# First steps of a fused cross-attention and ternary feed-forward kernel: packed small operands, another order of loads and of VectorE work, and constant matmuls at the start

### What is the reference?

```python
# x, ctx: (8, 256, 512) f32
def attention(input1, input2):                 # input1 = layernorm(x), input2 = ctx
    theta_x = einsum('ld,bdt->btl', theta_w, input2) + theta_b
    phi_x   = einsum('ld,bdt->blt', phi_w, input1) + phi_b[:, None]
    p       = softmax(einsum('btl,bls->bts', theta_x, phi_x))
    g_x     = einsum('ld,bdt->btl', g_w, input1) + g_b
    t_x     = einsum('bts,bsl->blt', p, g_x)
    h       = relu((t_x - mu) * rsqrt(var + eps) * gamma + beta)   # mu, var over (l, t)
    return einsum('ol,blt->bot', out_w, h) + out_b[None, :, None] + input2
def bitlinear(x, w):                           # w: ternary by its mean |w|; x: 8 bit by its row's max
    ...
def ffn(x):                                    # w1, w2: (2048, 512), w3: (512, 2048)
    return bitlinear(silu(bitlinear(x, w1)) * bitlinear(x, w2), w3)
x = x + tanh(g_xattn) * attention(layernorm(x), ctx)
x = x + tanh(g_ffn) * ffn(layernorm(x))
```

### What was edited?

Theta's weights, the biases and the gates come as one load (`pack_a`, ScalarE's queue), phi's and g's weights as a second (`pack_b`, SyncE's queue, behind the context of batch 0), gamma, beta and the output weights as a third (`pack_c`). Packing is done on the host; a row of a pack is contiguous. The two halves of batch 0's x come as two loads, and its statistics, root and normalisation go half by half. TensorE runs 14 matmuls of a 128 x 128 constant before the first projection; GpSimd fills that constant first. In the order of loads `c` of batch 2 and `x` of batch 3 move up among the pieces of the second weight matrix. On VectorE `x_norm(1)` moves ahead of batch 0's row maxima, `residual(0)` behind them, the absolute sums of the first weight matrix from the end of batch 0 into batch 1, and there are three of them in place of two; ScalarE has one fewer.

```diff
@@ SyncE
-            load_x(0)
+            sp.dma_start(x2[:, 0:T], x_v[0][:, 0]).then_inc(xa_loaded, 16)
+            sp.dma_start(x2[:, T:2 * T], x_v[0][:, 1]).then_inc(x_loaded[0], 16)
             load_c(0)
+            sp.dma_start(pb[:, :], pack_b).then_inc(pb_loaded, 16)
             load_x(1)
             load_c(1)
             load_weight(0, 0)
...
             load_weight(0, 3)
-            for dst, src in ((gam[:, :], gamma), (bet[:, :], beta), (out_w[:, :], out_wt)):
-                sp.dma_start(dst, src).then_inc(consts_loaded, 16)
+            sp.dma_start(pc[:, :], pack_c).then_inc(pc_loaded, 16)
+            load_c(2)
             load_weight(1, 0)
+            load_x(3)
             load_weight(1, 1)
-            load_c(2)
             load_weight(1, 2)
             load_weight(1, 3)
-            load_x(3)
             load_c(3)
@@ GpSimd
+            G.memset(avg[:, :], 1.0 / P).then_inc(ident_made, 1)
             G.memset(ident[:, :], 0.0).then_inc(ident_made, 1)
             G.memset(identb[:, :], 0.0).then_inc(ident_made, 1)
-            G.memset(avg[:, :], 1.0 / P).then_inc(ident_made, 1)
...
+            def x_root_first():
+
+                for o in range(DH):
+                    pool.wait_ge(xvar_ready, o + 1)
+                    link.inc(G.tensor_scalar(xve[:, o:o + 1], xmv[:, o, 1:2], LN_EPS, 1.0, ALU.add, ALU.mult))
+                    link.wait(pool)
+                    power(xrs[:, o:o + 1], xve[:, o:o + 1]).then_inc(xrstd_ready, 1)
...
-            x_root(0)
+            x_root_first()
             gated_context(0)
             x_root(1)
@@ ScalarE
-            load_projection(theta_w, theta_wt, theta_w_loaded)
-            act.dma_start(biases[:, :], biases_in).then_inc(small_loaded, 16)
-            act.dma_start(gates[:, :], gates_in.rearrange("(a n) -> a n", a=1).to_broadcast([P, 2]))\
-                .then_inc(small_loaded, 16)
-            load_projection(phi_w, phi_wt, phi_w_loaded)
-            load_projection(g_w, g_wt, g_w_loaded)
-            act.wait_ge(small_loaded, 16 * NSMALL)
-            A.activation(tg[:, :], gates[:, :], ACT.Tanh).then_inc(gates_ready, 1)
+            act.dma_start(pa[:, :], pack_a).then_inc(pa_loaded, 16)
+            act.wait_ge(pa_loaded, 16)
+            A.activation(tg[:, :], gates, ACT.Tanh).then_inc(gates_ready, 1)
...
-                1: (None, (M, 0, 2), (M, 0, 3), (M, 0, 4), (M, 0, 5), (M, 0, 6), (M, 0, 7)),
+                1: (None, (M, 0, 3), None, (M, 0, 4), (M, 0, 5), (M, 0, 6), (M, 0, 7)),
@@ VectorE
             def x_stats(b, o):
+                if b == 0:
+                    dve.wait_ge((xa_loaded, x_loaded[0])[o], 16)
+                    link.inc(V.bn_stats(xst[:, o], x_tile(o)))
+                    link.wait(dve)
+                    V.bn_aggr(xmv[:, o], xst[:, o]).then_inc(xvar_ready, 1)
+                    return
...
                 low_part(i, ph, b_ph, 1, ph_ready, phl_ready)
+                if i == 1:
+                    weight_abs(0)
...
+                if i == 0:
+                    x_norm(1)
                 row_max(i, 0)
                 if i >= 2:
                     tx_var(i - 2)
-                residual(i)
+                if i >= 1:
+                    residual(i)
                 row_max(i, 1)
                 if i == 6:
                     prep_max(0, 0)
                 if i >= 2:
                     tx_norm(i - 2)
+                if i == 1:
+                    weight_abs(1)
                 row_max(i, 2)
-                if i + 1 < B:
+                if 1 <= i < B - 1:
                     x_norm(i + 1)
                 row_max(i, 3)
                 if i == 0:
-                    weight_abs(0)
-                    weight_abs(1)
+                    residual(0)
+                elif i == 1:
+                    weight_abs(2)
@@ TensorE
+            pe.wait_ge(ident_made, 1)
+            for _ in range(14):
+                mm(b_st[:, 0:P], avg[:, :], avg[:, :], start=True, stop=True)
             for i in range(B):
                 theta(i)
```

More of the change, by code:

```diff
@@ L32, in wait, with gated_cross_attention_bitffn @@
         eng.wait_ge(self.sem, self.n)
-def gated_cross_attention_bitffn(nc, x, ctx_in, gates_in, biases_in, theta_wt, phi_wt, g_wt, gamma, beta, out_wt, w1t, w2t, w3t,
-                                 out):
+def gated_cross_attention_bitffn(nc, x, ctx_in, pack_a, pack_b, pack_c, w1t, w2t, w3t, out):
     B, D, T = x.shape
-    L = theta_wt.shape[1]
+    L = pack_b.shape[1] // 4
     FF = w1t.shape[1]
@@ L80, in gated_cross_attention_bitffn @@
         hn = sb("hn", [P, T])
[L81 to L88, removed]
+        pa = sb("pa", [P, D + 5 + DH])
+        pb = sb("pb", [P, 2 * D])
+        pc = sb("pc", [P, 2 * T + D])
+        theta_w = pa[:, 0:D].rearrange("p (h l) -> p h l", h=DH)
+        biases = pa[:, D:D + 3 + DH]
+        gates = pa[:, D + 3 + DH:D + 5 + DH]
+        phi_w = pb[:, 0:D].rearrange("p (h l) -> p h l", h=DH)
+        g_w = pb[:, D:2 * D].rearrange("p (h l) -> p h l", h=DH)
+        gam, bet, out_w = pc[:, 0:T], pc[:, T:2 * T], pc[:, 2 * T:2 * T + D]
         tg = sb("tg", [P, 2])
@@ L145, in up_banks @@
             return (pair0, pair2, pair1)[(n - 8) % 3]
-        (consts_loaded, theta_w_loaded, phi_w_loaded, g_w_loaded, small_loaded, ident_made, gates_ready, xvar_ready, xrstd_ready, xn_ready, cb_made,
+        (pa_loaded, pb_loaded, pc_loaded, xa_loaded, ident_made, gates_ready, xvar_ready, xrstd_ready, xn_ready, cb_made,
          xc_made, proj_done, th_ready, ph_ready, g_ready, thl_ready, phl_ready, sc_done, smax_ready, exp_done, rsum_ready,
@@ L151, in gated_cross_attention_bitffn @@
          wq_done) = [sem(n) for n in (
-            "consts_loaded", "theta_w_loaded", "phi_w_loaded", "g_w_loaded", "small_loaded", "ident_made", "gates_ready", "xvar_ready",
+            "pa_loaded", "pb_loaded", "pc_loaded", "xa_loaded", "ident_made", "gates_ready", "xvar_ready",
             "xrstd_ready", "xn_ready", "cb_made", "xc_made", "proj_done", "th_ready", "ph_ready", "g_ready", "thl_ready",
@@ L172, in gated_cross_attention_bitffn @@
         dve_chain, pool_chain = sem("dve_chain"), sem("pool_chain")
-        NSMALL, NCONST = 2, 3
         block = ctx.enter_context(nc.Block())
@@ L285, in x_root @@
                 pool.wait_ge(xvar_ready, 2 * i + 2)
-                if i >= 1:
-                    pool.wait_ge(xn_ready, 2 * i)
+                pool.wait_ge(xn_ready, 2 * i)
                 link.inc(G.tensor_scalar(xve[:, :], xmv[:, :, 1], LN_EPS, 1.0, ALU.add, ALU.mult))
@@ L418, in _ @@
             A = nc.scalar
-            def load_projection(dst, src, loaded):
-                act.dma_start(dst[:, :, :], src.rearrange("(h p) l -> p h l", p=P)).then_inc(loaded, 16)
-            load_projection(theta_w, theta_wt, theta_w_loaded)
-            act.dma_start(biases[:, :], biases_in).then_inc(small_loaded, 16)
-            act.dma_start(gates[:, :], gates_in.rearrange("(a n) -> a n", a=1).to_broadcast([P, 2]))\
-                .then_inc(small_loaded, 16)
-            load_projection(phi_w, phi_wt, phi_w_loaded)
-            load_projection(g_w, g_wt, g_w_loaded)
-            act.wait_ge(small_loaded, 16 * NSMALL)
-            A.activation(tg[:, :], gates[:, :], ACT.Tanh).then_inc(gates_ready, 1)
+            act.dma_start(pa[:, :], pack_a).then_inc(pa_loaded, 16)
+            act.wait_ge(pa_loaded, 16)
+            A.activation(tg[:, :], gates, ACT.Tanh).then_inc(gates_ready, 1)
             def weight_abs(k, p):
-                if p % 2 == 0:
+                if p % 2 == 0 or (k, p) == (0, 3):
                     act.wait_ge(w_loaded[k % 2][p // 2], 16 * (k // 2 + 1))
@@ L599, in x_stats @@
                     link.wait(dve)
-                    if b >= 1:
-                        dve.wait_ge(xrstd_ready, b)
+                    dve.wait_ge(xrstd_ready, b + 1)
                     for k in range(DH):
@@ L606, in x_norm @@
                 dve.wait_ge(xvar_ready, 2 * b + 2)
-                dve.wait_ge(xrstd_ready, b + 1)
                 if b >= 1:
+                    dve.wait_ge(xrstd_ready, b + 2)
                     dve.wait_ge(proj_done, 3 * b)
                 for o in range(DH):
+                    if b == 0:
+                        dve.wait_ge(xrstd_ready, o + 1)
                     V.tensor_scalar(xn[:, o], x_tile(2 * b + o), xmv[:, o, 0:1], xrs[:, o:o + 1], ALU.subtract, ALU.mult)\
@@ L676, in weight_part @@
             def weight_part(k):
-                dve.wait_ge(wabs_done, 8 * k + 6)
+                dve.wait_ge(wabs_done, 8 * k + 5)
                 link.wait(dve)
@@ L760, in _ @@
                     dve.wait_ge(gates_ready, 1)
-                    dve.wait_ge(consts_loaded, 16 * NCONST)
+                    dve.wait_ge(pc_loaded, 16)
                 if i in (2, 4, 7):
@@ L897, in theta @@
                 if i == 0:
-                    pe.wait_ge(theta_w_loaded, 16)
+                    pe.wait_ge(pa_loaded, 16)
                 elif i == 1:
```

(23 more changed lines are left out.)

### What does the profiler show before the change?

One profiled execution on the slowest core, in us unless ns is written; L12 is line 12 of the kernel. 1 busy time (PEld: TensorE's weight loads), 2 busy tenths in 40 slices (PEclk: granted clock), 3 DMA queues, 4 the chain that ended last, 5 costly groups with the idle time before them and its releaser, 6 DMA issues.

```text
span 320.0 us, 4356 instructions
## 1 busy us (share of the span) xinstructions
PE 299.1 (93%) x1334; PEld 157.5 (49%) x1334; DVE 238.6 (75%) x514; ACT 197.3 (62%) x345; POOL 195.1 (61%) x295
## 2 busy tenths in 40 slices
PE   1787999999999999999988999999999999999994
PEld 1165565657575757554333344444444444444442
DVE  2366586879696979578779878798777976867582
ACT  1148898978989874857774573644736456445431
POOL 2306094958494827866619877788667686665520
PEclk9998999999999999999999999999999999999999
DMA  6999905353502001001031445434284334451242
GB/s 194 398 415 415 393 26 197 134 197 131 197 2 67 0 1 35 0 0 36 0 66 23 78 99 131 99 68 106 58 133 98 63 77 93 86 144 31 69 98 98
DMA packets 51606, 36.45 MB, mean 114 GB/s; under 512 B 41216, under 2 KB 42112, under 8 KB 50560
## 3 DMA queue, kind: packets, MB, share of 16 engines
q1 hardware_dynamic: 50480, 35.79, 38.3%
q10 hardware_dynamic: 1104, 0.40, 0.5%
HBM read 22.02 MB, written 4.19 MB: 82 GB/s over the span
## 4 chain that ended last, share of the span: by engine, by line
PE 66%; ACT 13%; DVE 9%; issue 8%; DMA 2%; POOL 1%; SPq 0%; DVEq 0%; ACTq 0%; POOLq 0%
PE bank L1010 29%; PE bank L1029 16%; PE bank L956 4%; ACT wq L435 4%; PE bank L938 4%; ACT prob L482 4%; PE bank L949 4%; PE bank L969 3%; PE bank L925 3%; ACT probT L478 2%; PE bank L905 2%; DMA c_sb<-ctx_in_dram 2%; DVE stage L726 1%; DVE x L668 1%; DVE m L731 1%
## 5 line engine op out<-in xcount | busy, mean ns | idle before, releaser
L1010 PE MATMUL bank<-wq,stage 128*128 128x512 bf16 x512 | 114.3, 379 | 2.7 <-DVE stage L726 2.7
L1010 PEld LDWEIGHTS bank<-wq,stage 128*128 128x128 bf16 x512 | 49.8, 98 | 65.9 <-DVE stage L726 5.0
L726 DVE SCALAR_TENSOR_TENSOR stage<-bank,s,stage 128x512 f32<-128x512 f32 x64 | 47.7, 745 | 31.0 <-PE bank L1010 21.4
L507 ACT ACTIVATE xn<-stage 128x1024 f32<-128x1024 f32 x32 | 33.8, 1055 | 47.3 <-DVE stage L726 47.3
L1029 PE MATMUL bank<-wq,prob 128*128 128x512 bf16 x256 | 57.7, 379 | 0.7 <-ACT prob L583 0.7
L501 ACT ACTIVATE stage<-bank,s 128x512 f32<-128x512 f32 x64 | 42.8, 680 | 21.8 <-PE bank L1010 19.8
L299 POOL TENSOR_SCALAR prob<-prob,rsum 128x512 f32<-128x512 f32 x32 | 21.6, 696 | 44.3 <-DVE rsum L632 44.3
L366 POOL TENSOR_SCALAR stage<-stage,hsc 128x1024 f32<-128x1024 f32 x30 | 33.4, 1123 | 21.5 <-DVE hsc L746 21.5
L1029 PEld LDWEIGHTS bank<-wq,prob 128*128 128x128 bf16 x256 | 25.0, 98 | 30.9 <-issue 0.9
L731 DVE TENSOR_REDUCE m<-stage 128x1 f32<-128x1024 f32 x32 | 38.9, 1216 | 0.8
L938 PE MATMUL bank<-ph,th 128*128 128x512 f32 x96 | 36.7, 496 | 0.0
(11 more groups left out here) (102 smaller groups left out, 412.8 us busy)
## 6 DMA issues: line engine op xcount, KB each, us to landing
x<-x_dram SPq DMA_DIRECT2D x8, 512.0 KB, 7.4
c_sb<-ctx_in_dram SPq DMA_DIRECT2D x8, 512.0 KB, 4.3
stage<-w1t_dram SPq DMA_DIRECT2D x4, 1024.0 KB, 15.1
stage<-w2t_dram SPq DMA_DIRECT2D x4, 1024.0 KB, 16.2
stage<-w3t_dram SPq DMA_DIRECT2D x4, 1024.0 KB, 5.6
out_dram<-stage SPq DMA_DIRECT2D x16, 256.0 KB, 2.3
prob<-prob SPq DMA_TRANSPOSE x30, 3.2
gam<-gamma_dram SPq DMA_DIRECT2D x1, 256.0 KB, 17.3
```

The lines of the kernel that those rows point to most:

```text
L507: A.activation(junk, h_sb[t % 2][:, half * HF:(half + 1) * HF], ACT.Square, accum_out=ssq[:, half:half + 1]).then_inc(sq_done, 1)
L726: V.scalar_tensor_tensor(h_sb[k][:, c * 512:(c + 1) * 512], up_banks(n)[1][:, :], s12[:, u % 2, 1, k:k + 1], sil[n % 3], ALU.mult, ALU.mul ...
L1010: last = mm(bank[:, :], turned[:, row:row + P], wq[:, at:at + 512], start=q == 0, stop=q == KI - 1)
```

### What were the times without the change?

| | us |
|---|---|
| median of 3 runs | 320.73 (319.45 to 320.74) |
| profiled execution, own time | 322.08 |
| its span in the profile | 320.0 |
| TensorE (PE) busy | 299.1 (93%) |
| VectorE (DVE) busy | 238.6 (75%) |
| ScalarE (ACT) busy | 197.3 (62%) |
| GpSimd (POOL) busy | 195.1 (61%) |

### Faster or slower?

Change in run time: -2.3%.

The changed kernel takes 312.84 us (median of 4 runs, 312.64 to 313.08) against 320.09 us (319.35 to 320.74) for the kernel before in the same comparison: a ratio of 0.9774, interval 0.9749 to 0.9799, or 7.25 us. The prediction was 312.3 us.

The account below looks back on a forecast made before the run. TensorE, busy 19.46 of 20 us from 36 us on, left only the first 36 us to shorten. Five terms summed to 8.35 us, plus 1 us for the clock, less 1 us: 312.3 us, between 308.8 and 316.5.

Parts of the forecast that it names:

- The first theta at the rate of the later ones: Start of batch 0 on TensorE: constant matmuls ahead bring theta from 3.75 to 1.88 us, a gain of 1.87 us.
- No waits for phi's and g's weights: TensorE's chain of batch 0: weight waits of 2.34 and 0.44 us go, phi's matmuls gain 1.7 us.
- The 2 us wait for the probabilities: Behind batch 0's softmax: with the reductions moved to batch 1, TensorE's 2.00 us wait for normalised probabilities should vanish.
- These five terms: Batch 0 on TensorE: theta 1.87, phi's wait 2.34, phi's matmuls 1.7, g's wait 0.44, probabilities 2.0; sum 8.35 us.
- The granted clock staying up: Around the probabilities wait: clock averaging 0.83 over 10 us should stay up without idle time before, an estimated 1 us more.
- One microsecond off: Batch 1: reductions ahead of row maxima, first scores' longer way through VectorE, second weight matrix queued later; 1 us taken off.
- The case against: Stretch behind the head: moved reductions and later weight pieces stall ScalarE, 94% full; head's gain lost, 323 us; slower 0.04.
- One absolute-value pass fewer on ScalarE: ScalarE loses one absolute-value pass, said to help where it is nearly full; no size given.

Follow-up runs that it names:

- second trace: The changed kernel measured once more, beside the packed loads alone on the same chip: 313.18 us, ratio 0.9721 to the kernel before.

### Why the prediction held, and where a step of it failed

The forecast was 312.3 us, a gain of 8.4 us; the gain measured is 7.25 us by the medians and 10.1 us by the traces. The change gains because TensorE's serial chain of batch 0 loses its holes: the first transposes of probabilities start 9.11 us earlier (29.20 to 20.09 us). Another 0.96 us are won from there to the first addition to x (57.59 to 47.52 us), and everything behind follows as before, since both kernels need 262.4 us from it to the end.

*The first theta at the rate of the later ones, 1.87 us.* Right: 3.75 us became 1.88, and without the constant matmuls it was 3.75 again, with 1.31 us more on phi; the kernel then took 315.75 us, and 3.1 us more by the traces, counted from the start of theta because the landing of the context moves that start. Phi's share varies: behind a half-rate theta and with no wait it took 1.88, 2.42 and 3.19 us in three traces. The Trainium skill, "TensorE: Matmul & The Clock Gate", Part 1, says that the throttled state is the default and activity releases it; the trace agrees, since the same four matmuls take 1.88 us once the engine has been at work. The data need not follow at once: in two other traces the context came 0.91 and 1.45 us after the last constant matmul, and theta took 1.95 us. With the five small loads put back it came 2.77 us after, and theta took 3.65 us.

*No waits for phi's and g's weights (2.34 and 0.44 us), phi's matmuls from 3.56 to about 1.9 us (1.7 us).* Right in the changed trace: phi and g follow without idle time, and phi takes 1.88 us. With the packed loads as the only change both waits are gone too, but phi takes 2.42 us, so its full rate is not theirs alone. They are worth 4.46 us (3.0 to 5.9) of 8.95 measured side by side, about half of the gain.

*The 2 us wait for the probabilities.* Right: gone, and back (1.99 us) when VectorE's old order in batch 0 alone was put back, which took 316.07 us. The pieces of that order, the reductions, the residual and the normalisation of the next x, were not put back one by one.

These five terms, 8.35 us predicted, measure 8.33. What the sum did not have leads to 9.11: phi of batch 1 no longer waits 0.41 us for the normalised x; theta starts 0.35 us later (6.79 for 6.44 us), behind the constant matmuls; and 0.72 us more, most of it because the records of groups of matmuls with no wait between them overlap (phi starts at 8.51 us, theta ends at 6.79 + 1.88 = 8.67), some 0.16 us at each of the four places where a wait went. The split of batch 0's x and the loads that moved up in SyncE's order were never undone; what they are worth is not shown.

*The granted clock staying up, an estimated 1 us.* Right, and a little small: 0.83 became 1.00. From the first transposes to the first addition to x the kernel before took 28.39 us, with the clock down behind the wait; with the packed loads as its only change it had the same wait (1.99 us) and a clock of 1.00, and took 27.09 us. That is 1.3 us for the clock, one trace each. So the wait does not lower the clock in every execution. With the packed loads alone, two of four executions show a mean clock of 1.0 and spans of 314.0 and 314.1 us, two 0.994 to 0.995 and 316.7 and 316.1. Of 14 further executions of the kernel before, seven show 1.0 (318.7 us span on average), seven 0.989 to 0.995 (320.3).

*One microsecond off for reductions inside batch 1, VectorE's longer way to the first scores and later weight pieces.* This step failed, in its cause and in its size: 0.34 us are lost, and they are lost to ScalarE. From the first transposes to the first addition to x the changed kernel takes 27.43 us, against the 27.09 with the packed loads alone, both at a clock of 1.00. The place is the first matmuls on the transposed probabilities of batch 0, which ScalarE copies. In the changed kernel they wait 0.46 us for that copy (the row is from its second trace; in the first the same wait stands at 22.28 us), with the packed loads alone they do not:

```profile
23.28 1.12 PE L969 MATMUL bank<-probT,gs 128*128 128x512 f32 x2 [0.46 <-ACT probT L478]
...
26.39 1.12 PE L945 MATMUL bank<-probT,gs 128*128 128x512 f32 x2
```

The transposes now come 9 us earlier, while ScalarE is at its absolute-value passes: it comes onto the chain at 16.79 us and reaches the copy at 21.74. VectorE holds TensorE up once, for 0.48 us at 33.09 us, and that is made good by 37.13 us. In the 20 us stretch behind the head TensorE is busy 19.46 us in both kernels. The case against, ScalarE stalled and 2 us lost, named the right engine, but none of its absolute-value passes waits for data (idle before them 0.0 us on the page).

*One absolute-value pass fewer on ScalarE* was named as a help and given no number. Put back on ScalarE, it cost 1.0 us by the trace, with 28.37 us from the first transposes to the first addition to x; by time alone (313.86 us) that run can't be told from the changed kernel. So without that help the loss would have been 1.3 us.

The forecast had the clock and the deduction cancel, 1 us each; the traces show 1.3 us won and 0.34 lost. The traces differ by 10.1 us of span, the medians by 7.25 us. The profiled execution of the kernel before was a long one, 322.08 us against its median of 320.09, with the clock at 0.994; that is 2.0 us of the difference. The rest, 0.9 us, is that execution time and span lie 2.1 us apart in the profiled execution before and 3.0 after, and the runs don't say why. That a sum worked out from one long execution came within 0.5 us of the median is in part luck.

### What carries over to other kernels?

Cost a start-up from its serial chain: each wait and each half-rate matmul on it is worth its full time if the stage behind it is merely moved, which one late event shows (time from it to the end, in both traces). Then look which engine comes onto the chain once the holes are gone: here it was ScalarE, and one pass of 1.05 us taken from it kept 1.0 us of the gain. Have matmuls that wake TensorE end shortly before the data lands: here theta took 1.95 us after 1.45 us without work and 3.65 after 2.77. Load small operands in few, wide transfers; here that alone gave 4.46 us. A profile is one execution: before taking a difference of two traces for the gain, see whether each lies near its own median.

### What did the runs show of the hardware?

With the five small loads the rate of all transfers dipped. The DMA view of the first 18 us, 40 slices of 0.45 us each (busy share in tenths, GB/s), of the kernel before:

```profile
DMA  0000269999989673458999999999999989899999
GB/s 0 0 0 0 55 240 382 368 386 404 326 266 278 210 187 91 113 184 294 328 391 412 439 415 453 444 388 410 432 403 385 486 364 449 343 388 405 410 464 414
```

From the 10th slice to the 16th (4.05 to 7.2 us) the rate falls from 404 to 91 GB/s, with 5.58 MB moved in the 18 us. The same view of the packed loads alone:

```profile
DMA  0000979999999999999999998979899999999989
GB/s 0 0 0 9 196 219 367 400 401 410 378 337 387 387 405 378 410 396 464 455 437 437 400 473 346 528 328 528 346 387 355 396 473 391 473 400 382 492 346 528
```

No slice falls under 328 GB/s from the seventh on, and 6.50 MB are moved. In the other traces with packed loads the lowest of these slices lies between 237 and 332 GB/s. With the five loads put back into the changed kernel the dip returned, down to 78 GB/s, and theta waited 2.77 us for the context, to 9.67 us. How much of that wait is due to the five loads is not shown: the kernel before, with the same dip, started theta at 6.44 us, and with packed loads but no constant matmuls the context let it start at 8.32 us. The Trainium skill, "DMA: Bandwidth & Descriptors", "Issuing engines are not separate DMA queues", says that transfers started by ScalarE and SyncE run on the same 16 DMA engines and interleave. This case agrees in that SyncE's loads lose the rate while ScalarE's five are under way. But the busy share of the engines falls in the same slices, to three tenths in the 16th, so the packets of the five did not fill them; what held the transfers up is not shown. Which of the five does it (rows of 512 bytes, or the 8 to 20 bytes a row of gates and biases) was not tried.

Behind an idle time of TensorE of 2.0 us the granted clock fell in some executions and not in others. In the kernel before it read 0.68 from 28 to 32 us and with VectorE's old order 0.50 from 24 to 26 us, which is half rate; with the packed loads alone, behind the same wait, 1.00. The price was 1.3 us by the two traces (28.39 against 27.09 us from the first transposes to the first addition to x). In the first 12 us of the kernel before the clock column reads 1.00 although theta took 3.75 us, twice its later time: there the column does not show the half rate, and the durations do.
